# Token-order operand tables and one joined block between second attention and self attention

### What does this kernel compute?

```python
# second layer, xa = cross attention output before its projection
x = x + tanh(g_xattn[1]) * (xa @ W_o + b_o)
xin = layernorm(x)                          # eps 1e-5
xn = g1 * xin * rsqrt(mean(xin * xin) + 1e-6)
q, k, v = split(xn @ w_qkv)                 # 16 heads of 8
q, k = rope(q), rope(k)
scores = where(causal, q @ k.T / sqrt(8), -inf)
y = softmax(scores) @ v                     # then @ w_o, and a mixture of experts
```

### Which lines change?

One block replaces the projection, the two norms, the rotary step and the operand block. It works by halves of the tokens, takes the second norm's mean square from the first norm's variance, and writes the six products' parts of queries and keys into two bf16 tables in token order, 64 columns per head, with zeros and ones set by GpSimd. Self attention's block then makes its operands itself as 128 TensorE transposes of 128x128, eight into one bank, copied out by ScalarE (two of the first four by VectorE). Its maxima are formed in jobs of up to two banks, with the causal mask laid down first by a product over four tiles, and its units go long halves first, then short halves. The other norms with a gain fold two multiplications into one instruction.

```diff
-            if gain is not None:
-                for i in range(NT):
-                    last = nc.vector.tensor_scalar(scaled[:, i, :], src[:, i, :], rstd[:, i:i + 1], None, ALU.mult)
-                chain.link(last)
             for i in range(NT):
                 if gain is None:
                     ins = nc.vector.tensor_scalar(out_tok[:, i, :], src[:, i, :], mv[:, i, 0:1], rstd[:, i:i + 1],
                                                   ALU.subtract, ALU.mult)
                 else:
-                    ins = nc.vector.tensor_tensor(out_tok[:, i, :], scaled[:, i, :], gain, ALU.mult)
+                    ins = nc.vector.scalar_tensor_tensor(out=out_tok[:, i, :], in0=src[:, i, :], scalar=rstd[:, i:i + 1], in1=gain,
+                                                         op0=ALU.mult, op1=ALU.mult)
...
+def heads_block(nc, A, T, xin, xn, gains):
...
+    def place(s, f, j):
+        r = 2 + HD0 * j
+        return (AQ, AK)[s][:, HT * f:HT * f + HT, :, :].rearrange("p t h r -> p (t h) r")[:, :, r:r + HD0]
...
+            nc.gpsimd.memset(AK[:].rearrange("p t h r -> p (t h r)").bitcast(U32), 0).then_inc(zeroed, 1)
+            nc.gpsimd.memset(AQ[:].rearrange("p t h r -> p (t h r)").bitcast(U32), 0).then_inc(zeroed, 1)
+            pool.wait_ge(zeroed, 2)
+            nc.gpsimd.memset(AK[:, :, :, 0:1], 1.0).then_inc(zeroed, 1)
+            nc.gpsimd.memset(AQ[:, :, :, 1:2], 1.0).then_inc(zeroed, 1)
+            nc.gpsimd.memset(V2[:, :, :, HD0:VW], 1.0)
+            for f in range(2):
+                for s in range(2):
+                    for j in HIGH[s][1:]:
+                        pool.wait_ge(high, 2 * f + s + 1)
+                        nc.gpsimd.tensor_copy(place(s, f, j), place(s, f, HIGH[s][0]))
...
+            def heads(f):
+                for i in range(HT * f, HT * f + HT):
+                    pe.wait_ge(tile_ready, i + 1)
+                    nc.tensor.transpose(tp[:, f, i - HT * f, :], xn[:, i, :], T["ident"][:]).then_inc(transposed, 1)
+                pe.wait_ge(xT_ready, f + 1)
+                for i in range(HT * f, HT * f + HT):
+                    if i >= 4:
+                        pe.wait_ge(copied, i - 3)
+                    nc.tensor.matmul(pp[:, i % 4, 0:3 * D], xT[:, i * P:(i + 1) * P], w[:], start=True, stop=True).then_inc(qkv_done, 1)
...
+            act.wait_ge(zeroed, 4)
+            for f in range(2):
+                for s in range(2):
+                    act.wait_ge(turned, 2 * f + s + 1)
+                    nc.scalar.activation(place(s, f, HIGH[s][0]), by_head(rot[:, s], f), ACT.Copy).then_inc(high, 1)
+            for f in range(2):
+                for s in range(2):
+                    act.wait_ge(rested, 2 * f + s + 1)
+                    nc.scalar.activation(place(s, f, MID[s][0]), by_head(rest[:, s], f), ACT.Copy).then_inc(mid, 1)
+            nc.scalar.activation(V2[:, :, :, 0:HD0], qkv[:, :, 2 * D:3 * D].rearrange("p i (h d) -> p i h d", d=HD0), ACT.Copy)
+            for f in range(2):
+                for s in range(2):
+                    nc.scalar.activation(place(s, f, MID[s][1]), by_head(rest[:, s], f), ACT.Copy)
...
+            def split(f):
+                dve.wait_ge(turned, 2 * f + 2)
+                for s in range(2):
+                    dve.wait_ge(high, 2 * f + s + 1)
+                    nc.vector.tensor_tensor(by_head(rest[:, s], f), by_head(rot[:, s], f), place(s, f, HIGH[s][0]),
+                                            ALU.subtract).then_inc(rested, 1)
+                dve.wait_ge(rested, 2 * f + 2)
+                for s in range(2):
+                    dve.wait_ge(mid, 2 * f + s + 1)
+                    nc.vector.tensor_tensor(place(s, f, LOW[s][0]), by_head(rest[:, s], f), place(s, f, MID[s][0]), ALU.subtract)
...
+            join(0)
+            join(1)
+            dve.wait_ge(rloaded, 32)
+            turn(0)
+            turn(1)
+            split(0)
+            split(1)
...
+    UNITS = [(g, 1) for g in range(NG)] + [(g, 0) for g in reversed(range(NG))]
...
+    flat = sp2[:].rearrange("p s i q -> p (s i) q").bitcast(BF16)
+    MOVES = [(pr, s) for pr in range(H0 // 2) for s in (1, 0)]
+    EARLY = 4
...
+    def jobs_of(v):
+        f = UNITS[v][1]
+        wide = [(kind, b, 0, 0) for b in range(2) for kind in ("diag", "edge")]
+        narrow = [("mid", 0, 0, i) for i in range(2)]
+        if f == 1:
+            wide += [("full", b, q, 0) for b in range(2) for q in range(2)]
+            narrow += [("one", b, q, i) for b in range(2) for q in range(2, 4) for i in range(2)]
         out = []
-        for x in range(8):
-            i = 4 * f + x % 4
-            if i < 4:
-                out += [(q, 0, (i + 1) * P, True, 0) for q in (x, x + 8)]
-            else:
-                out += [(q, 0, HALF, False, 0) for q in (x, x + 8)]
-                out += [(q, HALF, (i - 3) * P, True, 1) for q in (x, x + 8)]
-        return out + [None]
-    ENT = [(u, e) for u in range(NU0) for e in entries(u % 2)]
-    first = [next(n for n, (v, _) in enumerate(ENT) if v == u) for u in range(NU0)] + [len(ENT)]
-    PAIR = [(u, t, b) for u in range(NU0) for t in range(4 * (u % 2) + 4) for b in range(2)]
+        for n in range(max(len(wide), len(narrow))):
+            out += wide[n:n + 1] + narrow[n:n + 1]
+        return [(v,) + j for j in out] + [(v, "shift", 0, 0, 0)]
+    JOBS = [j for v in range(NU0) for j in jobs_of(v)]
...
+    lead = shift_job[0] + 3
...
+                if kind == "diag":
+                    for i in range(2):
+                        nc.tensor.matmul(mp[:, i, :], T["ident16"][:], tri[:, 0, :].unsqueeze(1).broadcast_to([P, 4, P]),
+                                         start=True, stop=True)
+                    for x in range(4):
+                        for i in range(2):
+                            ins = product(mp[:, i, x * P:(x + 1) * P], v, b, i, x, off + x * P, P, False)
+                elif kind == "edge":
+                    for i in range(2):
+                        product(mp[:, i, 0:3 * P], v, b, i, 3, off, 3 * P, True)
+                    for i in range(2):
+                        ins = product(mp[:, i, 3 * P:HALF], v, b, i, 1, off, P, True)
+                elif kind == "full":
+                    for i in range(2):
+                        ins = product(mp[:, i, :], v, b, i, q, 0, HALF, True)
+                elif kind == "mid":
+                    for x in range(2):
+                        ins = product(mp[:, 2, 2 * x * P:2 * (x + 1) * P], v, x, h, 2, off, 2 * P, True)
+                else:
+                    ins = product(mp[:, 2, :], v, b, h, q, 0, HALF, True)
...
+            def move(n):
+                pr, s = MOVES[n]
+                if n >= 4:
+                    moved(n - 4)
+                for t in range(NT):
+                    ins = nc.tensor.transpose(flat[:, n % 4, t * P:(t + 1) * P], (T["AQ"], T["AK"])[s][:, t, 2 * pr:2 * pr + 2, :],
+                                              T["ident16"][:])
+                ins.then_inc(otransposed, 1)
...
+            while done < lead:
+                if JOBS[done][0] == 0:
+                    while at < min(len(MOVES), EARLY + done * (len(MOVES) - EARLY) // (shift_job[0] - 2)):
+                        move(at)
+                        at += 1
+                job(done)
+                done += 1
+            moved(len(MOVES) - 1)
...
+            for n, (pr, s) in enumerate(MOVES):
+                if n >= EARLY or s == 0:
+                    act.wait_ge(otransposed, n + 1)
+                    nc.scalar.activation((Q2, K2)[s][:, pr, :], flat[:, n % 4, :], ACT.Copy).then_inc(okept, 1)
...
-    norm_block(nc, "ln3", x, xin, T["xT"], T["ident"], EPS_LN)
...
-    norm_block(nc, "rms1", xin, xn, T["xT"], T["ident"], EPS_RMS, gains[:, 0, :])
     m1 = Mem(nc)
     T["V2"] = m1.sb("V2", [P, NT, H0, VW])
+    T["AQ"], T["AK"] = m1.sb("queries_by_token", [P, NT, H0, HD1], BF16), m1.sb("keys_by_token", [P, NT, H0, HD1], BF16)
+    heads_block(nc, A, T, xin, xn, gains)
     T["K2"] = m1.sb("K2b", [P, H0 // 2, N], BF16)
     T["Q2"] = m1.sb("Q2b", [P, H0 // 2, N], BF16)
-    T["qT"], T["kT"] = m1.sb("qT", [P, N]), m1.sb("kT", [P, N])
-    rope_block(nc, A, T)
-    operand_block(nc, "q2", A, T, None, T["qT"], T["kT"], None)
     T["Oraw"] = m1.sb("Oraw2", [P, NU0, HALF])
     self_block(nc, A, T)
```

More of the change, by code:

```diff
@@ L1832, in attention1_block @@
     m.close()
-def project1_block(nc, A, T):
+def heads_block(nc, A, T, xin, xn, gains):
     m = Mem(nc)
-    x = T["x"]
+    x, AQ, AK, V2 = T["x"], T["AQ"], T["AK"], T["V2"]
+    xT = T["xT"]
+    HT = NT // 2
     bo = m.sb("bo1", [P, D])
@@ L1842, in project1_block, with by_head @@
     O1 = m.sb("O1", [P, PR1, N])
-    oloaded = m.sem("p1_o_loaded")
+    w = m.sb("w_qkv", [P, 3 * D])
+    cs = m.sb("cos_sin", [P, 2, NT, HD0 // 2])
     tot = m.sb("tot1", [P, NT, D])
-    yp = m.ps("yp1", [P, 2, 4, D])
-    loaded = m.sem("p1_loaded")
-    projected = m.sem("p1_projected")
```

(231 more changed lines are left out.)

74 lines of the change are left out of this document (24 added, 50 removed).

### What does the profiler show before the change?

How to read it: one execution, slowest core, us unless ns; L and a number is a source line. 1 busy time by engine, 2 the same in 40 slices (tenths; PEclk the granted TensorE clock), 3 DMA queues, 4 the chain that set the end, 5 groups by cost and what they waited for, 6 DMA issues and landing times. The chain is left out here.

```text
span 3014.7 us, 38881 instructions
## 1 busy us (share of the span) xinstructions
PE 2585.3 (86%) x15252; PEld 905.5 (30%) x15252; DVE 2285.4 (76%) x2969; ACT 1602.9 (53%) x1765; POOL 73.5 (2%) x115
## 2 busy tenths in 40 slices
PE   5688888898898987797999999999999999349976
PEld 3111111111111111473343334333333433212234
DVE  4899989899999920525798999899898975335438
ACT  3867777777777787223444444444444445114432
POOL 3000000000000000001000000000000000000000
PEclk8579999999999999799999999999999999556788
DMA  7400000000000001102200000000000000120000
GB/s 170 108 1 1 1 1 1 1 1 1 1 1 1 1 1 43 57 1 75 101 1 1 23 27 1 4 23 27 4 23 27 1 8 1 41 93 1 1 10 8
DMA packets 42125, 67.08 MB, mean 22 GB/s; under 512 B 8151, under 2 KB 29634, under 8 KB 40440
## 3 DMA queue, kind: packets, MB, share of 16 engines
q1 hardware_dynamic: 38552, 49.24, 5.6%
q0 software_dynamic: 2816, 14.03, 1.7%
q10 hardware_dynamic: 576, 1.33, 0.2%
HBM read 44.55 MB, written 19.95 MB: 21 GB/s over the span
## 5 line engine op out<-in xcount | busy, mean ns | idle before, releaser
L812 ACT ACTIVATE probs<-bank 128x1024 f32<-128x1024 f32 (+1 forms) x816 | 788.2, 1021 | 236.4 <-PE bank L678 235.4
L778 DVE TENSOR_REDUCE cmax<-bank 128x1 f32<-128x493 f32 (+1 forms) x973 | 844.3, 920 | 66.2 <-PE bank L666 42.3
L1758 ACT ACTIVATE probs<-scores,pen 128x1024 f32<-128x1024 f32 (+1 forms) x408 | 454.7, 1114 | 520.5 <-PE scores L1573 496.3
L1668 DVE TENSOR_REDUCE cmax<-maxps 128x2 f32<-128x986 f32 (+1 forms) x563 | 498.1, 908 | 43.7 <-PE maxps L1553 42.2
L1687 DVE TENSOR_TENSOR sums<-sums,probs 128x1024 f32<-128x1024 f32 (+1 forms) x400 | 486.1, 1215 | 54.6 <-ACT probs L1758 51.7
L666 PE MATMUL bank<-K,Q 50*128 50x493 bf16 x1456 | 386.9, 385 | 86.9 <-DVE cmax L778 75.6
L1588 PE MATMUL scores<-probs,Vs 128*64 128x512 f32 (+1 forms) x1632 | 448.9, 629 | 0.8 <-ACT probs L1758 0.8
L690 PE MATMUL bank<-probs,V 128*9 128x512 f32 (+1 forms) x3264 | 438.5, 610 | 5.7 <-ACT Oraw L791 5.1
L678 PE MATMUL bank<-Q,K 50*128 50x512 bf16 (+1 forms) x1632 | 359.6, 388 | 11.1 <-ACT probs L812 8.7
L666 PEld LDWEIGHTS bank<-K,Q 50*128 50x128 bf16 x1456 | 94.5, 93 | 574.7 <-DVE cmax L778 551.2
L1570 PE MATMUL scores<-qH,kH 64*128 64x512 f32 x816 | 236.7, 541 | 2.7 <-DMA shift<-negmT 2.7
(11 more groups left out here) (277 smaller groups left out, 2157.0 us busy)
## 6 DMA issues: line engine op xcount, KB each, us to landing
v_dram<-probs SPq DMA_DIRECT2D x12, 768.0 KB, 3.9
K<-k_parts_dram SPq DMA_DIRECT2D x36, 200.1 KB
Vs<-v_dram POOLq DMA_DIRECT2D x3, 1664.0 KB, 6.7
Vs<-v_dram POOLq DMA_DIRECT2D x3, 1600.0 KB, 6.6
e_w<-in_L_ffn_w SPq DMA_DIRECT2D x16, 256.0 KB, 5.5
ctx_sb<-in_ctx SPq DMA_DIRECT2D x1, 2400.0 KB
ctx_sb<-in_ctx SPq DMA_DIRECT2D x12, 192.0 KB, 7.1
k_parts_dram<-k_parts SPq DMA_DIRECT2D x6, 384.0 KB, 7.7
```

The source lines that it names most:

```text
L778: nc.vector.tensor_reduce(cmax[:, u % 2, n:n + w], mp[:, bank_of(k):bank_of(k) + w, 0:MW], AX.X, ALU.max).then_inc(maxed, 1)
L812: nc.scalar.activation(probs[0:kn, T0 % 2, 2 * b:2 * b + 2, :], sp2[0:kn, n % 2, :, :], ACT.Exp, scale=scale).then_inc(probs_ready, 1)
L1668: nc.vector.tensor_reduce(cmax[:, u % 2, n:n + w], mp[:, b:b + w, 0:MW], AX.X, ALU.max).then_inc(maxed, 1)
L1758: nc.scalar.activation(probs[0:kn, T0 % PROBS, :, :], sp2[0:kn, T0 % 2, :, :], ACT.Exp, bias=T["pen"][0:kn, 1, t:t + 1], scale=scale).then ...
```

### What were the times without the change?

| | before |
|---|---|
| median of three | 3015.66 us (3014.83 to 3016.76) |
| profiled execution | 3016.52 us, span 3014.7 us |
| mean granted TensorE clock | 0.904 of full |
| TensorE, VectorE, ScalarE, GpSimd busy | 2585.3, 2285.4, 1602.9, 73.5 us |
| projection's first addition to self attention's first instruction of VectorE | 2586.30 to 2678.75 us |
| self attention's exponentials | 2704.80 to 2879.5 us |

### What was predicted before the run?

A chain of short steps before self attention and TensorE inside it were taken to bound the kernel; 39 us to the first exponential plus 35 after, about 74, plus 1 in the last norm, gave 2940 us, range 2907 to 2974.

### Did it help?

The kernel now needs 2.7% less time.

| | before | after |
|---|---|---|
| median | 3015.24 us (3014.47 to 3016.76) | 2935.11 us (2932.56 to 2938.14) |
| span of the profiled execution | 3014.7 us | 2933.5 us |
| mean granted TensorE clock | 0.904 | 0.92 |

The ratio is 0.973, with a 95% interval of 0.9715 to 0.9746: the changed kernel is 80 us faster. The prediction said 2940 us.

A forecast was written before the change was run, and what follows sets the result against it.

The forecast's parts named there:

- Self attention 55 us sooner: Second attention to self attention: the joined block lets self attention begin near 2624 us, 55 us sooner.
- join and norm: In the joined block: joining and norming both halves of the tokens takes about 14 us.
- the rotary step: In the joined block: turning queries and keys takes about 11 us.
- split: In the joined block, after the rotary step: the split takes about 9 us.
- boundary: Between the joined block and self attention: the block boundary takes about 3 us.
- A lead of 42 us: Self attention's start to first exponential: grows from 26 to about 42 us, first exponential near 2666 us, 39 us sooner.
- the 128 added transposes: Before the first exponential: at 0.27 us each, overlapped a little, they cost about 30 us of TensorE.
- Exponentials in 140 us: After the first exponential: 174.7 us shrink to about 140, 35 less, through less TensorE work and long halves first.
- The last norm, 1 us sooner: In the last norm, after self attention: a gain of 1 us.
- The strongest counter-case: Self attention: TensorE stays at 0.50 clock, exponentials take 180 us, strided writes slow the new block 35 us; near 3016 us.

### Why was the prediction right, and which two steps missed?

**The main cause** is the stretch between second attention and self attention, 113.8 us before and 56.9 us after: 57 of the 81 us. With the operands sent through DRAM again, behind the joined block, this stretch took 91.4 us and the kernel 2965.55 us, 30 more than the changed one. So 34.5 of the 57 us are that way: transposes back, the split in channel order, stores and gathers, of which the last 28 us have hardly an engine at work. The other 22 us are what the norms and the rotary step save by halves in one block; which part of that comes from the halves and which from the missing block boundaries was not separated. With the joined block and the tables alone the kernel took 2960.38 us, with self attention's new order and wide jobs alone 2985.71 us, against 3016.17 us: 56 and 30 us, which nearly add to the 80 us of the whole.

**Self attention 55 us sooner: right.** The stretch shrank by 57.0 us. The parts were sized from the old steps and held: join and norm 12.8 us (14 predicted), the rotary step 10.9 (11, though 2.2 of it are a slowdown told below) after a wait of 4.1 us that the prediction left out, split to its last ScalarE copy 8.2 (9), boundary 1.8 (3); and the projection's first addition came 2.3 us earlier after second attention.

**A lead of 42 us, from the start of self attention to its first exponential: wrong, it took 28.6.** The prediction priced the 128 added transposes at 0.27 us each, the mean duration of a 128x128 product of the mask, and so at about 30 us of TensorE, of which it let 16 us lengthen the lead. But products in a row overlap. Half of the transposes, those of the queries, in the changed kernel:

```profile
L2210 PE MATMUL scores<-ident,queries_by_token 128*128 128x128 bf16 x64 | 5.8, 244 | 0.0
```

Each took 0.24 us from start to end, yet the 64 kept TensorE busy for only 5.8 us, and the 64 of the keys for as long: 11.6 us in all, against the 30 predicted. Eight in a row took 1.06 us at the 0.50 clock of the lead's start and 0.62 us once the clock was at full, which it was within 6 us. And they ran largely where TensorE would have waited for VectorE's reductions: without any transposes, and otherwise the same jobs, the lead took 30.0 and 29.9 us at a clock of 0.50. So they cost nothing here: they fill waits, and with them the granted clock of the lead was higher, 0.80. How much each of the two gives was not separated. What sets this lead is VectorE's chain of reductions, with 1.4 us of waits in the 17 us from the first of them to the last. That does not hold for every lead: with the joined block and the small maxima jobs of before, TensorE was busy in 30.4 of 31.7 us, and the lead was 5.7 us longer than before.

**Exponentials in 140 us: too short, they took 150.5.** The direction was right (less TensorE work, a gain of 24.2 us against 35 predicted). The step that missed is that TensorE's work was turned into time without a term for its waits and for the clock behind them. The granted clock was 0.79: it fell eight times, seven of them in or within 2 us behind a wait of 1.1 to 1.7 us (six for VectorE, one for ScalarE), and stayed at 0.50 for up to 17 us. Filling the waits at the end of the maxima with 56 products whose results are overwritten took the clock to 0.95, the exponentials to 136.1 us and the kernel from 2931.98 to 2919.89 us on the same chip. The Trainium skill, "TensorE: Matmul & The Clock Gate", section "A second HAM failure mode: psum-queue depth-cycling", describes short idles between groups of products that make the clock swing between its two levels; the trace agrees: behind a wait of 1.17 us the clock went from full to 0.50, and after 2707 us back to full. Such waits were not new. The kernel before had them (0.95 to 1.55 us) with a TensorE busy in 93% of the stretch, and its clock was lower still, 0.71, with 36 us at 0.50 in one piece. So the busy share of a stretch alone does not tell its clock.

**Long halves first:** with the old order put back the exponentials took 11.5 us more and the lead 4.3 us less, some 6 us in the median, with times that overlap. Before, the last short and the last long half ran 7.4 and 16.3 us with no maxima to form beside them; now only a short half of 7.5 us does.

**The last norm, 1 us sooner:** right, the rest of the kernel fell from 135.2 to 133.9 us.

**The strongest counter-case,** a TensorE that keeps the 0.50 clock through self attention and strided writes that cost 35 us, did not come about: ScalarE's copies into the table took 0.61 to 0.64 us each, as much as the 0.63 us of the contiguous ones before, and the clock of the exponentials was higher than before, 0.79 against 0.71.

So the total, 5 us off, owes part of its accuracy to luck, two misses against each other: 13 us too long for the lead, 10 us too short for the exponentials.

**What stays open:** the same instructions of the exponentials took 174.7 us at a clock of 0.71 in the kernel before and 165.4 us at 0.77 behind the joined block, and the changed self attention took 141.5 us at 0.86 behind the old blocks and 148.3 us at 0.81 with the way through DRAM put back, neither with transposes in its lead. Why the clock differs between them was not isolated. That the moment at which the stage begins shifts the clock's falls is a guess. With 141.5 us the 140 predicted would have been right, so the size of that miss depends on a clock that no run here explains in full.

### What carries over to other kernels?

A round trip through DRAM that only changes a layout is priced by the stretch in which no engine works, here 28 us; TensorE transposes placed into its own waits replaced it at no visible cost, but only where there were waits: beside the small jobs of before they made the lead 5.7 us longer. Price a row of products by the busy time of the row and not by the mean duration of one. When work is taken off TensorE, the gain has to be read together with the granted clock of the stretch: look for waits of a microsecond or so and what the clock does behind them. A sum can be right with two wrong terms, so compare it term by term.

### What did the hardware show that was not expected?

- Added work made the kernel faster: 56 more products of 512 columns, their results overwritten, 46 of them inside the exponentials with 12.1 us busy, shortened that stretch from 150.4 to 136.1 us and raised its clock from 0.79 to 0.95.
- The clock fell behind a single wait of 1.17 us, after 8 us in which TensorE was busy for 7.69. Once fallen it stayed at 0.50 through 12 us with 11.56 busy, and in the kernel before through 36 us with 34.80 busy.
- GpSimd's copies of 512 bf16 elements inside a strided table took 0.7 to 1.0 us each, and beside them VectorE was slower. The same four products of the rotary step took 1.43 us in the first half of the tokens, 2.66 and 1.83 us in the second, where GpSimd copies, and 1.42 us there when the way through DRAM was put back and GpSimd had no copies to do:

```profile
2607.10 1.42 DVE L1987 TENSOR_TENSOR rope_terms<-qkv,cos_sin 128x256 f32<-128x256 f32 x4
```

With GpSimd's copies the rotary step of the second half took 6.6 us from its first term to its end, without them 4.4. These 2.2 us lie on the chain to self attention.
